# A graph and embedding kernel on one core: setup loads, flag gathers, packing and gathered categories rearranged

### What does this kernel compute?

```python
# N = 62500 nodes, D = 64, L = 3, E = 125000 edges, CATE = 5, OFF = 1250, CONT = 8
deg = segment_sum(ones(E), dst, N)
dis = where(deg > 0, rsqrt(maximum(deg, 1.0)), 0.0)
norm = dis[src] * dis[dst]
x = node_emb; out = x / (L + 1)
for _ in range(L):
    x = segment_sum(x[src] * norm[:, None], dst, N)
    out = out + x / (L + 1)
ce = cate_table[cate.T] * (cate.T != 0)[..., None]
cate_emb = layer_norm(ce.reshape(E, CATE * D) @ Wc + bc, ln1_g, ln1_b)
mu = cx.mean(0); var = ((cx - mu) ** 2).mean(0)          # cx: E x CONT features
cont_emb = layer_norm(((cx - mu) * rsqrt(var + EPS) * bn_g + bn_b) @ Wq + bq, ln2_g, ln2_b)
seq = layer_norm(relu(concatenate([cate_emb, cont_emb], 1)) @ Wm + bm, ln3_g, ln3_b)
y = (concatenate([out[src], out[dst], seq], 1) @ Wf + bf).reshape(-1)
```

### What was edited?

The plan: the flags superblock no longer has gathered categories, one more plain superblock stands between it and the active one, the first superblock of layers 2 and 3 has categories 0 and 1 gathered in place of 0 alone, and a superblock with both gathered is added behind the layers (the plain remainder shrinks to fit). Setup: the cont, category and edge loads wait for the table's load, and the load of the gather indices moves from ScalarE's queue to GpSimd's. Flags: an indicator of a degree above zero, made first, is stored for the flag gathers in place of the finished inverse root. The steps of the active superblock come two at a time, those of the layers are reordered, the loading of the scattered sums and the final additions are reordered, and several stores are split by partitions (112 and 13).

```diff
     plan += [(1, [dict(cats=(2,), nodes=0)])]
-    plan += [(1, [dict(cats=(0, 1), flags=True)]), (1, [dict()]), (1, [dict(scale=True)])] + [(1, [dict()])] * 8
+    plan += [(1, [dict(flags=True)]), (1, [dict()]), (1, [dict(scale=True)])] + [(1, [dict()])] * 9
     plan += [(1, [dict(active=True)])]
     for n in range(1, LAYERS + 1):
-        plan += [(1, [dict(cats=(0, 1) if n == 1 else (0,), graph=(n, 0))]), (1, [dict(graph=(n, 1))])]
+        plan += [(1, [dict(cats=(0, 1), graph=(n, 0))]), (1, [dict(graph=(n, 1))])]
         plan += [(1, [dict(graph=(n, 2), nodes=n, close=n)])]
+    plan += [(1, [dict(cats=(0, 1))])]
     rest = NSB - sum(n * len(p) for n, p in plan)
...
         nround2 = sb("nround2", [P, 2], i32)
+        wsum = sb("wsum", [128, 8])
         bst6 = sb("bst6", [P, len(XPARTS), CONT])
...
         bnb1 = sb("bnb1", [CONT, 1])
-        rq = sb("rq", [XROWS, 2])
+        rq = wsum[0:XROWS, 6:8]
         wqs = sb("wqs", [XROWS, D])
...
         wc = sb("wc", [D, CATE, D])
-        wsum = sb("wsum", [128, 8])
         T16 = sb("T16", [P, KT, CATE, 2 * D], f16)
...
         s_slots_s, s_gsfree = [sem(f"s_slots_ready{h}") for h in range(2)], [sem(f"s_turn_taken{h}") for h in range(2)]
-        s_dis, s_disst, s_merged = sem("dis_ready"), sem("dis_stored"), sem("lists_merged")
+        s_pos, s_disst, s_merged = sem("indicator_ready"), sem("dis_stored"), sem("lists_merged")
         s_flag, s_cnt2, s_call2, s_nr2, s_act = sem("flags_gathered"), sem("active_counted"), sem("active_reduced"), sem("active_rounds_ready"), sem("active_list_ready")
...
             sp.dma_start(tabT, tableT).then_inc(s_tabT, 16)
+            sp.wait_ge(s_tabT, 16)
             for a, b in HEADS:
...
             sp.wait_ge(s_y, 1)
-            sp.dma_start(y, ys).then_inc(s_out, 16)
-            sp.wait_ge(s_out, 16)
+            for a, b in HEADS:
+                sp.dma_start(y[a:b, :], ys[a:b, :]).then_inc(s_out, 16)
+            sp.wait_ge(s_out, 32)
         @block.gpsimd
...
             G.partition_all_reduce(tmax[:, 1:2], tmax[:, 0:1], 128, RMAX).then_inc(s_tall, 1)
+            for a, b in HEADS:
+                pool.dma_start(slot_c[a:b, :, :, :], cate_tiles[0:NSLOT, a:b, :].rearrange("s p (c t) -> p s c t", c=CATE)[:, :, CATE - len(CATS):CATE, :]).then_inc(s_slots, 16)
             pool.wait_ge(s_cmax, 1)
...
                 pool.wait_ge(s_utab, l + 1)
-                pool.dma_start(u_d[l].rearrange("(p h) k -> p h k", p=P), utab).then_inc(s_ust, 16)
-                pool.wait_ge(s_ust, 16 * (l + 1))
+                for a, b in HEADS:
+                    pool.dma_start(u_d[l].rearrange("(p h) k -> p h k", p=P)[a:b, :, :], utab[a:b, :, :]).then_inc(s_ust, 16)
+                pool.wait_ge(s_ust, 32 * (l + 1))
             def graph_gathers(n):
...
             def flag_gathers():
-                pool.wait_ge(s_dis, 1)
-                pool.dma_start(dis_d.rearrange("(p h) o -> p (h o)", p=P), dis[:, :]).then_inc(s_disst, 16)
-                pool.wait_ge(s_disst, 16)
+                pool.wait_ge(s_pos, 1)
+                for a, b in HEADS:
+                    pool.dma_start(dis_d.rearrange("(p h) o -> p (h o)", p=P)[a:b, :], un[a:b, 0, :]).then_inc(s_disst, 16)
+                pool.wait_ge(s_disst, 32)
                 for t in range(SLOTS):
...
                 take_slots(0, GS_FIRST + GS)
+                for h in range(2):
+                    pool.wait_ge(s_dsc[h], rounds * (16 * TOP))
+                    pool.sem_inc(s_own["pool"], 1)
+                pool.dma_start(yd, yd_d.rearrange("(p c) o -> p (c o)", p=P)).then_inc(s_ydl, 16)
                 pool.wait_ge(s_slots_s[1], 1)
...
                     pool.wait_ge(s_slots_s[h], GS_TURNS + 1)
-                    pool.wait_ge(s_dsc[h], rounds * (16 * TOP))
-                    pool.sem_inc(s_own["pool"], 1)
-                pool.dma_start(yd, yd_d.rearrange("(p c) o -> p (c o)", p=P)).then_inc(s_ydl, 16)
             pool.wait_ge(s_t16st, 32 * len(CATS))
...
             A = nc.scalar.activation
+            act.wait_ge(s_tabT, 16)
             for a, b in HEADS:
...
                     act.dma_start(ends[a:b, k, :], x[a:b, :]).then_inc(s_ends, 16)
-            for a, b in HEADS:
-                act.dma_start(slot_c[a:b, :, :, :], cate_tiles[0:NSLOT, a:b, :].rearrange("s p (c t) -> p s c t", c=CATE)[:, :, CATE - len(CATS):CATE, :]).then_inc(s_slots, 16)
             act.wait_ge(s_w4, 1)
...
                     if n:
-                        dve.wait_ge(s_ust, 16 * n)
+                        dve.wait_ge(s_ust, 32 * n)
                 add(scale)
...
                     dve.wait_ge(s_pass, 1)
+                    V.tensor_scalar(un[:, 0, :], acc[0][0:P, 0:HI], 0.0, None, ALU.is_gt).then_inc(s_pos, 1)
                     V.tensor_scalar(degm[:, :], acc[0][0:P, 0:HI], 1.0, None, ALU.max).then_inc(s_degm, 1)
...
                 add(inverse)
-                def together():
-                    link(V.tensor_tensor(dis[:, :], dis[:, :], degm[:, :], ALU.mult))
-                    dve.sem_inc(s_dis, 1)
-                add(together)
+                add(lambda: link(V.tensor_tensor(dis[:, :], dis[:, :], degm[:, :], ALU.mult)))
                 add(lambda: merge(2, 4))
...
                     return [first, lambda: add_up().then_inc(s_outt, 1)]
-                return [first] + max_steps(xl) + [lambda: link(add_up())] + [lambda: None] * 4 + scale_steps(n)
+                return [first] + max_steps(xl) + [lambda: None] * 3 + scale_steps(n) + [lambda: link(add_up())]
             def shift(q, count):
...
                 if flags:
-                    steps = max_steps(xnode)
+                    steps = [lambda: dve.wait_ge(s_disst, 32)] + max_steps(xnode)
                 if scale:
...
                     first_step = AT_NODE_STEPS if nodes else 5
-                    if v >= first_step and v - first_step < len(steps):
-                        steps[v - first_step]()
-                    assert first_step + len(steps) <= NKT
+                    pace = 2 if active else 1
+                    for step_now in steps[pace * (v - first_step):pace * (v - first_step + 1)] if v >= first_step else ():
+                        step_now()
+                    assert first_step + -(-len(steps) // pace) <= NKT
                     if v == 40 and not last:
...
             dve.wait_ge(s_ydl, 16)
+            link(V.tensor_scalar(yd, yd, k0[:, 1:2], None, ALU.add))
+            dve.wait_ge(s_fs, 2)
+            link(V.tensor_tensor(num3[:, :], num3[:, :], var3[:, :], ALU.mult))
+            link(V.tensor_tensor(num3[:, :], num3[:, :], yd, ALU.add))
             for h in range(2):
...
                 dve.wait_ge(s_gsfree[h], GS_TURNS + h)
-            link(V.scalar_tensor_tensor(ys, yd, k0[:, 1:2], ys, ALU.add, ALU.add))
-            dve.wait_ge(s_fs, 2)
-            link(V.tensor_tensor(num3[:, :], num3[:, :], var3[:, :], ALU.mult))
             V.tensor_tensor(ys, ys, num3[:, :], ALU.add).then_inc(s_y, 1)
...
```

### What does the profiler show before the change?

One profiled execution on the slowest core, in us unless ns is written; L12 is line 12 of the kernel. 1 busy time (PEld: TensorE's weight loads), 2 busy tenths in 40 slices (PEclk: granted clock), 3 DMA queues, 4 the chain that ended last, 5 costly groups with the idle time before them and its releaser, 6 DMA issues.

```text
span 3604.9 us, 67592 instructions
## 1 busy us (share of the span) xinstructions
PE 3356.5 (93%) x16136; PEld 1673.1 (46%) x16136; DVE 3163.2 (88%) x7172; ACT 2627.1 (73%) x5523; POOL 2698.6 (75%) x2012
## 2 busy tenths in 40 slices
PE   1588889997998999999999999999999999999997
PEld 0354544443544544444444444444444444444443
DVE  4988798896787799999999999999999999999996
ACT  2453457775977888787777777787777777787876
POOL 0577687776765578888888888888888888888882
PEclk9998799998999999999999999999999999999998
DMA  7444332222222122222222222222222222222221
GB/s 155 121 106 110 92 80 56 55 54 56 35 43 46 32 68 51 58 49 61 48 59 51 55 55 52 58 48 61 46 60 49 57 53 54 57 50 60 46 61 27
DMA packets 113120, 219.54 MB, mean 61 GB/s; under 512 B 79987, under 2 KB 86051, under 8 KB 97002
## 3 DMA queue, kind: packets, MB, share of 16 engines
q1 hardware_dynamic: 42351, 197.60, 16.8%
q0 software_dynamic: 65840, 16.69, 8.0%
q10 hardware_dynamic: 4811, 3.89, 0.6%
HBM read 202.90 MB, written 13.04 MB: 60 GB/s over the span
## 4 chain that ended last, share of the span: by engine, by line
PE 77%; POOL 9%; DVE 6%; issue 4%; ACT 2%; ACTq 1%; DMA 1%; DVEq 0%
PE bank L877 59%; POOL sqj L587 7%; PE bank L857 5%; PE bank L851 5%; PE bank L806 3%; PE bank L842 2%; DVE wide L1591 1%; ACTq L936 1%; PE bank L821 1%; POOL wide L587 1%; ACT oh_lo L1017 1%; DVE top L1313 1%; PE bank L809 1%; POOL gath L587 1%; DVE keys L1316 0%
## 5 line engine op out<-in xcount | busy, mean ns | idle before, releaser
L877 PE MATMUL bank<-wide,T 125*128 125x500 f16 x11820 | 2714.0, 377 | 81.9 <-DVE wide L1591 71.9
L1591 DVE TENSOR_SCALAR wide<-wide 125x1000 f16<-125x1000 f16 x5334 | 2317.7, 477 | 225.2 <-PE bank L877 213.7
L877 PEld LDWEIGHTS bank<-wide,T 125*128 125x128 f16 x11820 | 1129.4, 99 | 1489.5 <-issue 170.2
L587 POOL DMA_INDIRECT gs<-out_d,slot_src x946 | 1315.5, 1391 | 282.9 <-issue 272.8
L1037 ACT ACTIVATE wide<-dist,one 125x1000 f16<-125x1000 f16 x576 | 646.9, 1123 | 67.7 <-PE bank L877 36.4
L1028 ACT ACTIVATE dist<-wide 125x1000 f16<-125x1000 f16 x576 | 590.6, 1025 | 10.4 <-DVE wide L1535 7.6
L974 ACT ACTIVATE wide<-bank,sc_i 64x500 f32<-64x500 f32 x250 | 165.6, 669 | 323.7 <-PE bank L877 323.7
L587 POOL DMA_INDIRECT wide<-T_d,slot_cate x224 | 300.3, 1341 | 122.9 <-issue 88.3
L993 ACT ACTIVATE wide<-wide,b,g 128x500 f32<-128x500 f32 x250 | 200.6, 802 | 170.6 <-DVE wide L1548 167.8
L587 POOL DMA_INDIRECT sqj<-dis_d,listmem x160 | 237.8, 1487 | 69.2 <-issue 66.6
L857 PEld LDWEIGHTS bank<-wm,wide 128*125 128x125 f32 x2000 | 264.4, 194 | 37.3 <-ACT wide L993 3.6
(11 more groups left out here) (229 smaller groups left out, 2230.7 us busy)
## 6 DMA issues: line engine op xcount, KB each, us to landing
wide<-cate_d SPq DMA_DIRECT2D x125, 1220.7 KB
nodemem<-in_node SPq DMA_DIRECT2D x50, 312.5 KB, 3.1
gs<-out_d,slot_src POOLq DMA_INDIRECT x946
wide<-cxp_d SPq DMA_DIRECT2D x750, 15.6 KB
cxp_d<-wide SPq DMA_DIRECT2D x6, 875.0 KB
wide<-T_d,slot_cate POOLq DMA_INDIRECT x224, 4.1
wide<-in_cont SPq DMA_DIRECT2D x1, 3500.0 KB
u_d<-nodemem POOLq DMA_DIRECT2D x3, 976.6 KB, 6.7
```

The lines of the kernel that those rows point to most:

```text
L587: G.indirect_dma_start(out=out, out_offset=None, in_=table, in_offset=bass.IndirectOffsetOnAxis(index, 0)).then_inc(done, 16)
L877: ins = mm(psA[q][b][:, 0:BLK], lhsT=T16[:, j, c, :], rhs=onehot[kt % RING][:, b * BLK:(b + 1) * BLK], start=kt == 0, stop=kt == count - 1 ...
L1591: made = V.tensor_scalar(onehot[kt % RING], cate_b[q][:, c, :], float(P * jj), None, ALU.is_equal)
```

### What were the times without the change?

| | |
|---|---|
| measured | 3588.91 us |
| the profiled execution: its own time, and its span | 3606.98 us, 3604.9 us |
| TensorE, VectorE, ScalarE, GpSimd busy | 93%, 88%, 73%, 75% |
| one plain superblock in the chain (start to start) | 25.38 us |
| 60 one-hot matmuls of line 877 in the chain | 12.71 us |
| one category gather of line 587 | 1341 ns |
| its idle time before each, 88.3 us over 218 waits | 0.4 us |
| last VectorE operations of the chain (lines 1672, 1673) | 1.21, 1.20 us |

### What did the forecast say?

TensorE was taken to bound the kernel nearly everywhere, the change acting where it idles. Sum: 3589 - 5 (setup) - 27 (flags) - 5 (categories) + 1 (end) = 3553 us, between 3537 and 3571.

### Did it help?

Faster: a run takes 1.1% less time than it did.

The changed kernel takes 3552.47 us (median of 4 runs, 3549.71 to 3565.33) against 3592.20 us for the kernel before in the same comparison (4 runs, 3588.86 to 3602.86). The ratio is 0.9889, with a 95% interval of 0.9859 to 0.9919: about 40 us, or 1.1%, faster.

What follows compares the result with a forecast made beforehand.

Steps and rivals of the forecast that it cites:

- Setup: Before the feature sums: gather-index load off ScalarE's queue, sums start at 43 to 50 us, not 52.60; saves 5 us, at most 9.
- Flags: Around the flags' reader: gathers up to 22 us sooner, reader some 25 us later, VectorE's wait goes; 27 us saved, clock included.
- Categories: Flags superblock, layers 2 and 3 and behind: net two more gathered, about 3.5 us each if TensorE limits; counted as 5 us.
- End: Behind the last square root: one more VectorE add of 1.2 us, counted as 1 us more.
- GpSimd's reserve: Last layer's 30.0 us wait hides 16 new gathers of some 26 us; 50 us ahead of the end, some 32 eaten.

### Why the prediction held in its total and missed in its terms

The kernel went from 3592.2 to 3552.5 us; the forecast was 3553. The main cause is the start of GpSimd's 160 flag gathers, whose result VectorE reads in the superblock that lists the active edges. They now start 16.7 us sooner behind the packing stretch, so that VectorE's wait of 20.4 us for them is gone. With one plain superblock fewer in front of that reader there was still no wait, and the stretch of flags and layers took 1.5 us more, less than the 3.9 us by which unedited ones differ. With two gathered categories put ahead of the gathers as well, the wait is 22.5 us and the stretch another 17.2 us longer. The second cause is setup, 10.4 us, and it comes from one load moved to another queue: with that load alone back on ScalarE's queue setup is 11.3 us longer.

- **Setup, predicted -5 us (at most -9), profiled -10.4.** The mechanism was right: the issue of the gather-index load held ScalarE's queue for 44.40 us, and in the changed kernel GpSimd issues it in 3.86 us. The term was mis-sized: the sums start at 40.6 us, not at 43 to 50. The step that both big loads, made to wait for the table's load, land a little later was wrong in sign: without the two waits the sums started at 43.3 us, against 39.6 to 40.9 in the five kernels that have the waits and GpSimd's load, and setup was 1.1 us longer, no more than its scatter. The Trainium skill, DMA: Bandwidth & Descriptors, Issuing engine by pattern, says that DMAs issued from the sync and scalar queues are generally the faster ones. For this load of 96-byte pieces the trace does not agree: 44.40 us of issue on ScalarE's queue against 3.86 on GpSimd's, where the data landed 9.3 and 10.8 us after issue. The two are not quite alike, as larger loads stood ahead of it on ScalarE's queue.
- **Flags, predicted -27 us, profiled -18.8.** Counted as the superblocks around the reader: 80.7 us for two before (57.1 and 23.6), 87.3 for three after (25.4, 37.7, 24.2), one of them a plain one of 25.4 moved up. The prediction gave two reasons, gathers up to 22 us sooner and a reader 25 us later. The first alone is the cause: with the extra superblock taken out the wait stayed away and the stretch was 1.5 us longer, within its scatter. The step that failed in size was to take all of TensorE's 26 us of idle time around the reader, and some clock, for the wait's doing: in the changed kernel TensorE still idles 12.6 us in the same 100 us of the span, which hold the same reader.
- **Inside that term,** both edits of the start matter: the 16 category gathers taken from ahead, and the early indicator stored in place of the finished inverse root. With the 16 gathers gone but the finished root awaited, the first gather started 8.3 us later, VectorE waited 13.4 us, and the stretch was 16.9 us longer.
- **Categories, predicted -5 us net.** The prediction gave each gathered category 3.5 us where TensorE is the limit, two taken out and four put in. Four superblocks from the flags' on, where two categories are gathered no more, take 3.3 us longer (108.3 to 111.6), less than the 7 implied. The two behind the layers give 5.5 us, some 2.7 each. The two in layers 2 and 3 give nothing: undone, those layers take 257.2 us, and 257.0 with them. The layers' own chain runs through the table's store and GpSimd's gathers (in layer 2 a store of 5.19 us, and 5.90 us to the landing of a gather), and TensorE, busy 2.3 us less in the first two intervals of layer 2, idles instead. The wrong step was that the price of 3.5 us holds in the layers even partly.
- **What the prediction left out in the layers.** Layers 2 and 3 are some 5 us shorter than before (262.2 us), with the added category (257.0) or without it (257.2). What is left of the edits there is the order of the steps and the table's store in two parts. The trace shows the stores at 6.66 and 6.86 us in the chain before and at 5.19 and 4.79 after, 3.5 us together. Neither edit was taken back alone, so the cause of these 5 us stays open.
- **End, predicted +1 us, profiled -4.1.** The one more VectorE addition behind the last square root is there, with 1.2 us. The split of the final store was not priced: it leaves 3.5 us behind the last addition, and in one piece 6.7. The rest of the difference goes with the time that TensorE's granted clock is at half at the end, 24.6 us before and 16.1 after; what changed that was not tested. Of such stores the Trainium skill, DMA: Bandwidth & Descriptors, Why a DMA increments its semaphore by 16 and not by 1, says that a copy runs on the largest number of engines up to 16 that divides its slowest dimension, by which, as an estimate, 125 rows get 5 engines and 112 rows 16. The trace agrees in direction, with 6.7 against 3.5 us; it does not show how many engines each store used.
- **GpSimd's reserve, predicted as enough, was.** Its wait ahead of the output gathers fell from 30.0 to 4.6 us. Its last copy starts at 3530.3 us, 17.8 us before the last addition at 3548.1. Before the change that distance was 52.1 us (3544.9 to 3597.1); the prediction had 50, with some 32 to be eaten.

The terms add up to -36 us as predicted and to about -40 as measured. So the total came out near by offsetting errors, which is luck: setup and end were too small by some 10 us, the flags too large by 8. The match within 1 us is luck besides, as the kernel before alone has medians of 3592.2 to 3601.9 us in three comparisons.

### What carries over to other kernels?

When an engine waits for a long list of small transfers, look at when the list starts, not only at when it is read: here 16 gathers ahead of 160, and a result awaited in full where an early indicator was enough, each cost about 17 us at the other end. Look for small loads with many pieces, and at what stands ahead of them, on the queue of an engine that has work of its own. And before sparing an engine work, check that it is what the stretch waits for: the same two gathered categories gave 5.5 us in plain superblocks and nothing in the layers.

### What did the runs show of the hardware?

- The issue of one load of 96-byte pieces held ScalarE's queue for 44.40 us (37.20 us when put back). All of it is the load's second part, of 13 partitions; the first, of 112, took 0.38 and 0.39 us. When put back, the long issue starts at 9.74 us, and by 37 us only 193 packets of that queue had started, of 5311 in the first 70 us. There the first 96-byte piece moved at 37.9 us, so most of the hold passed behind the larger loads issued ahead. Before the change it moved at 18.1 us, and most of the hold passed while pieces moved. Whether the pieces or the loads ahead of them make it that long, no run separates. Before the change the first 70 us had 4811 packets on that queue, and after it 782. On GpSimd's queue the load went in few packets (it has 36 slots there and had 32 before), as the two halves of the DMA view of the first 70 us show (queue, packets, MB, share), before and after:

```profile
q10 hardware_dynamic: 4811, 3.89, 32.3%
```

```profile
q10 hardware_dynamic: 782, 3.50, 25.0%
q0 software_dynamic: 144, 0.43, 4.6%
```

- The same packing superblocks took 381.9 to 399.0 us in eight profiles. In each, one or two superblocks took 37 to 44 us in place of about 34, at changing places (superblocks 6 and 8 before, 4 after). The time at half clock in that stretch, from the clock's records, was 78.5 us before and 54.6 after, 44.4 and 61.4 in the two profiles at 382 us, and 78.5 in that at 399.0. So whole-kernel times here can't tell apart two versions that differ by a few us; of the stages, where nothing was edited, the plain superblocks repeat within 0.7 us, setup within 1.2 and flags and layers within 3.9.
- A flag gather takes 1.32 us at the median, but in the changed kernel 160 of them took 303.0 us from the first start to the last, 1.9 us each.
